# Experts over a block list of two sizes: 83 blocks of 384 choices and 10 of 256 in place of 92 of 384

**Trace summary.** The page is one execution under the profiler, slowest core; times in us unless marked ns, Lnnn a source line. Parts: engine busy times, 40 slices in busy tenths (PEclk is TensorE's granted clock), DMA queues, the critical chain, the costliest instruction groups (busy, mean ns, idle before and its releaser), DMA issues.

```text
span 1545.1 us, 30889 instructions
## 1 busy us (share of the span) xinstructions
PE 1454.5 (94%) x9278; PEld 1409.9 (91%) x9278; DVE 1103.2 (71%) x3112; ACT 964.2 (62%) x2133; POOL 1136.9 (74%) x907
## 2 busy tenths in 40 slices
PE   5899999899991699999999999999999999999996
PEld 4799889799981699999999999999999999999996
DVE  3589999788887466666667676767676767676764
ACT  1578888678871356565656565656566666666663
POOL 2127777677776488878878888878888878887885
PEclk8899999999995799999999999999999999999999
DMA  1356777344533244444444454544444444445453
GB/s 41 117 144 127 151 143 131 79 93 92 97 77 67 70 106 93 106 93 106 93 106 93 106 95 105 95 105 95 105 93 106 95 103 96 105 94 105 94 105 49
DMA packets 171976, 153.64 MB, mean 99 GB/s; under 512 B 56499, under 2 KB 148530, under 8 KB 171811
## 3 DMA queue, kind: packets, MB, share of 16 engines
q0 software_dynamic: 60160, 63.58, 25.9%
q1 hardware_dynamic: 111394, 88.06, 22.0%
q10 hardware_dynamic: 256, 0.02, 0.0%
HBM read 56.90 MB, written 58.49 MB: 75 GB/s over the span
## 4 chain that ended last, share of the span: by engine, by line
PE 66%; issue 0%; DMA 0%; POOL 0%; SPq 0%; DVE 0%; ACT 0%; POOLq 0%
PE ps_hid L1424 31%; PE ps_y L1435 21%; PE ps_y L1437 9%; PE ps_xT L1409 4%; POOL out L1323 0%; DMA xrow<-normalized_tokens,tab 0%; DMA tab<-slot_table 0%; SPq L1292 0%; SPq L1289 0%; DVE xmain_lo L1367 0%; SPq L1297 0%; ACT xmain_hi L1332 0%; DVE xrest_lo L1368 0%; SPq L1287 0%; DVE yrow L1396 0%
## 5 line engine op out<-in xcount | busy, mean ns | idle before, releaser
L1323 POOL DMA_INDIRECT out<-yrow,tab x276 | 438.2, 1588 | 125.1 <-issue 107.1
L1435 PE MATMUL ps_y<-wout,hid_hi 128*128 128x384 f32 x1656 | 483.4, 362 | 0.0
L1311 POOL DMA_INDIRECT xrow<-normalized_tokens,tab x276 | 384.6, 1393 | 96.6 <-issue 72.0
L1388 DVE SCALAR_TENSOR_TENSOR hid_lo<-ps_hid,hid_hi 128x384 fp32r<-128x384 f32 x552 | 307.9, 558 | 198.1 <-ACT hid_hi L1353 198.1
L1437 PE MATMUL ps_y<-wout,hid_lo 128*128 128x192 f32 x1656 | 414.6, 250 | 0.0
L1353 ACT ACTIVATE hid_hi<-ps_hid 128x384 fp32r<-128x384 f32 x552 | 271.7, 492 | 222.2 <-PE ps_hid L1424 222.2
L1437 PEld LDWEIGHTS ps_y<-wout,hid_lo 128*128 128x128 f32 x1656 | 316.4, 191 | 0.0
L1435 PEld LDWEIGHTS ps_y<-wout,hid_hi 128*128 128x128 f32 x1656 | 311.0, 188 | 0.0
L1036 POOL DMA_INDIRECT slot_table<-entry,idx x224 | 224.2, 1001 | 68.1 <-issue 65.6
L1361 ACT ACTIVATE yrow<-ps_y,tab 128x192 f32<-128x192 f32 x276 | 116.5, 422 | 160.3 <-PE ps_y L1437 159.0
L1424 PE MATMUL ps_hid<-xmain_hi,wmain_hi 128*128 128x384 f32 x552 | 187.9, 340 | 2.1 <-DVE xrest_lo L1368 2.1
(11 more groups left out here) (285 smaller groups left out, 2674.0 us busy)
## 6 DMA issues: line engine op xcount, KB each, us to landing
wrest<-wi_rest_all SPq DMA_DIRECT2D x92, 384.0 KB, 3.0
out<-h SPq DMA_DIRECT2D x64, 192.0 KB, 4.7
normalized_tokens<-xn SPq DMA_DIRECT2D x64, 192.0 KB
p<-in_x SPq DMA_DIRECT2D x127, 64.0 KB
wo_all<-in_L_ffn_wo SPq DMA_DIRECT2D x8, 576.0 KB
xrow<-normalized_tokens,tab POOLq DMA_INDIRECT x276, 3.3
out<-yrow,tab POOLq DMA_INDIRECT x276
normalized_tokens<-xn SPq DMA_DIRECT2D x64, 64.0 KB
```

The lines of the kernel that those rows point to most:

```text
L1311: pool.indirect_dma_start(xrow[:, b % 3, j, :], None, xs_dram, bass.IndirectOffsetOnAxis(ap=tab[:, b % 4, j, 0:1].bitcast(I32), axis=0), b ...
L1323: pool.indirect_dma_start(out, bass.IndirectOffsetOnAxis(ap=tab[:, b % 4, j, 0:1].bitcast(I32), axis=0), yrow[:, b % 2, j, :], None, bound ...
L1388: dve.scalar_tensor_tensor(hid[1][:, f, :], ps_h[:, f % 3, 0:TB], 0.0, hid[0][:, f, :].bitcast(F32), ALU.max, ALU.subtract).then_inc(h_lo, 1)
L1435: pe.matmul(ps_y[:, j, 0:2 * D], slots_f[0], wout[:, b % 2, f, :, :].rearrange("p h d -> p (h d)"), start=(f == 0), stop=False)
```

**Timings so far.**

- time, median of 3: 1549.26 us (1547.3 to 1549.73)
- the profiled execution, its span: 1546.81 us, 1545.1 us
- TensorE busy: 1454.5 us, 94%
- VectorE, ScalarE, GpSimd busy: 1103.2, 964.2, 1136.9 us
- TensorE busy, 640 to 900 us of the span: 260.00 of 260.00 us, granted clock 1.00
- block list on VectorE: 498.00 to 504.47 us of the span
- first product of the first block: 518.26 us

**Reference program.**

```
gate, idx = jax.lax.top_k(softmax(logits), 2)      # 2 choices of 8 experts
prio = cumsum(one_hot(idx)) ...                     # place in its expert; over C = 318 per group: dropped
expert_in  = einsum('gsec,gsd->egcd', dispatch, xg) # rows of 192
h          = relu(einsum('egcd,edf->egcf', expert_in, wi))   # 192 -> 768
expert_out = einsum('egcf,efd->egcd', h, wo)                 # 768 -> 192
out        = x + einsum('gsec,egcd->gsd', combine, expert_out)
```

**Patch.** The table is cut into units of 128 choices. The block loop is now 83 blocks of three units and then 10 of two, all operations sized accordingly; an expert's units go to three-unit blocks while there are any, its rest to two-unit blocks. The block list is computed with one block on each partition in place of all blocks on one partition. The ring of table rows has six places in place of four, and rows are gathered three blocks ahead in place of two. The constants for the list are made with the other routing constants and are left out here.

```diff
-NB = (2 * G * S + E * (TB - 1)) // TB
+SUBS = (2 * G * S + E * 127) // 128
+NBIG = SUBS // J - 4
+JM = 2
+TM = 128 * JM
+NMED = max([E] + [(s + min(E, s)) // 2 for s in range(SUBS - J * NBIG + 1)])
+NB = NBIG + NMED
+MAXMED = -(-(SUBS - J * NBIG) // JM)
+NTAB = 6
...
-        self.row = sb("block_row", [1, NB], I32)
-        self.wi_at = sb("block_wi_at", [1, NB], I32)
-        self.wo_at = sb("block_wo_at", [1, NB], I32)
+        self.row = sb("block_row", [128, 1], I32)
+        self.wi_at = sb("block_wi_at", [128, 1], I32)
+        self.wo_at = sb("block_wo_at", [128, 1], I32)
...
         dve.wait_ge(self.route, G * STEPS)
-        step(dve.tensor_tensor(self.more[:], self.spread(self.base[0:1, :], PER_EXPERT), self.thr[:], ALU.is_gt))
-        step(dve.tensor_reduce(self.cum[0][:, 8:16], self.more[:], AX.X, ALU.add))
-        for i, d in enumerate((1, 2, 4)):
-            src, dst = self.cum[i % 2], self.cum[1 - i % 2]
-            step(dve.tensor_tensor(dst[:, 8:16], src[:, 8:16], src[:, 8 - d:16 - d], ALU.add))
-        ends = self.cum[1][:, 8:16].unsqueeze(1).to_broadcast([1, NB, E])
-        step(dve.tensor_tensor(self.ge[:], self.spread(self.num[:], E), ends, ALU.is_ge))
-        step(dve.tensor_reduce(self.eb[:], self.ge[:], AX.X, ALU.add))
-        step(dve.tensor_tensor(self.ge_ends[:], self.ge[:], ends, ALU.mult))
-        step(dve.tensor_reduce(self.cb[:], self.ge_ends[:], AX.X, ALU.max))
-        step(dve.tensor_tensor(self.cb[:], self.num[:], self.cb[:], ALU.subtract))
-        step(dve.tensor_scalar(self.cb[:], self.cb[:], float(TB), None, ALU.mult))
-        step(dve.scalar_tensor_tensor(self.cb[:], self.eb[:], float(ECAP), self.cb[:], ALU.mult, ALU.add))
-        step(dve.tensor_scalar(self.out_lists.row[:], self.cb[:], float(E * ECAP), None, ALU.min))
+        step(dve.tensor_scalar(self.is_big[:], self.num[:], float(NBIG), None, ALU.is_lt), True)
+        step(dve.tensor_tensor(self.more[:], self.spread(self.base[:], PER_EXPERT), self.thr[:, :, J - 1::J], ALU.is_gt))
+        step(dve.tensor_scalar(self.size[:], self.is_big[:], float(TB - TM), float(TM), ALU.mult, ALU.add), True)
+        step(dve.tensor_scalar(self.skip[:], self.is_big[:], -float(TB), float(TB), ALU.mult, ALU.add), True)
+        step(dve.tensor_scalar(self.numb[:], self.is_big[:], float(NBIG), -float(NBIG), ALU.mult, ALU.add), True)
+        step(dve.tensor_reduce(self.big[0][:, 8:16], self.more[:], AX.X, ALU.add))
+        step(dve.tensor_tensor(self.numb[:], self.numb[:], self.num[:], ALU.add), True)
+        for src, dst, d in ((0, 1, 1), (1, 2, 2), (2, 1, 4)):
+            step(dve.tensor_tensor(self.big[dst][:, 8:16], self.big[src][:, 8:16], self.big[src][:, 8 - d:16 - d], ALU.add))
+        step(dve.tensor_scalar(self.left[:], self.big[1][:, 7:15], -1.0, float(NBIG), ALU.mult, ALU.add))
+        step(dve.scalar_tensor_tensor(self.used[:], self.left[:], 0.0, self.big[0][:, 8:16], ALU.max, ALU.min))
+        step(dve.scalar_tensor_tensor(self.rest[:], self.used[:], -float(TB), self.base[:], ALU.mult, ALU.add))
+        step(dve.tensor_tensor(self.over2[:], self.spread(self.rest[:], MAXMED), self.thr[:, :, 0:JM * MAXMED:JM], ALU.is_gt))
+        step(dve.tensor_reduce(self.medium[0][:, 8:16], self.over2[:], AX.X, ALU.add))
+        for src, dst, d in ((0, 1, 1), (1, 2, 2), (2, 1, 4)):
+            step(dve.tensor_tensor(self.medium[dst][:, 8:16], self.medium[src][:, 8:16], self.medium[src][:, 8 - d:16 - d],
+                                   ALU.add))
+        step(dve.tensor_tensor(self.cum[:], self.big[1][:], self.medium[1][:], ALU.subtract), True)
+        step(dve.scalar_tensor_tensor(self.rows[:], self.used[:], self.skip[:], self.rows[:], ALU.mult, ALU.add))
+        step(dve.scalar_tensor_tensor(self.cum[:], self.cum[:], self.is_big[:], self.medium[1][:], ALU.mult, ALU.add))
+        step(dve.tensor_scalar(self.past[:], self.cum[:, 8:16], self.numb[:], None, ALU.is_le), True)
+        step(dve.scalar_tensor_tensor(self.offs[:], self.cum[:, 7:15], self.size[:], self.rows[:], ALU.mult, ALU.subtract))
+        step(dve.tensor_reduce(self.eb[:], self.past[:], AX.X, ALU.add))
+        step(dve.tensor_scalar(self.past[:], self.names[:], self.eb[:], None, ALU.is_equal), True)
+        step(dve.tensor_scalar(self.spill[:], self.eb[:], float(E), float(E * ECAP), ALU.is_ge, ALU.mult))
+        step(dve.tensor_tensor(self.offs[:], self.offs[:], self.past[:], ALU.mult), True)
         step(dve.tensor_scalar(self.eb[:], self.eb[:], float(E - 1), None, ALU.min))
+        step(dve.tensor_reduce(self.at[:], self.offs[:], AX.X, ALU.add))
+        step(dve.scalar_tensor_tensor(self.at[:], self.numb[:], self.size[:], self.at[:], ALU.mult, ALU.subtract))
         dve.tensor_scalar(self.out_lists.wi_at[:], self.eb[:], float(F), None, ALU.mult)
-        dve.tensor_scalar(self.out_lists.wo_at[:], self.eb[:], float(FT * D), None, ALU.mult).then_inc(self.lists_ready, 1)
+        dve.tensor_scalar(self.out_lists.wo_at[:], self.eb[:], float(FT * D), None, ALU.mult)
+        dve.tensor_tensor(self.out_lists.row[:], self.at[:], self.spill[:], ALU.max).then_inc(self.lists_ready, 1)
...
+    def parts(b):
+
+        return J if b < NBIG else JM
+
+    def before(b):
+
+        return sum(parts(i) for i in range(max(b, 0)))
+
+    def gathered(b):
+
+        return 16 * sum(parts(i) for i in range(b % 3, b + 1, 3))
+
+    tab = sb("tab", [128, NTAB, J, 2])
     xrow = sb("xrow", [128, 3, J, DW])
...
         for b in range(NB):
-            row = sp.value_load(lists.row[0:1, b:b + 1], min_val=0, max_val=E * ECAP)
+            row = sp.value_load(lists.row[b:b + 1, 0:1], min_val=0, max_val=E * ECAP)
             if b >= 4:
                 rest(b - 2)
-                sp.wait_ge(added, 48 * (b - 3))
-                sp.wait_ge(y_ready, b - 3)
-            sp.dma_start(tab[:, b % 4, :, :].rearrange("p j w -> p (j w)"),
-                         tab_dram[bass.ds(row, TB), :].rearrange("(p j) w -> p (j w)", j=J)).then_inc(tab_in[b % 4], 16)
+            if b >= NTAB:
+                sp.wait_ge(added, 16 * before(b - NTAB + 1))
+                sp.wait_ge(y_ready, b - NTAB + 1)
+            nj = parts(b)
+            sp.dma_start(tab[:, b % NTAB, 0:nj, :].rearrange("p j w -> p (j w)"),
+                         tab_dram[bass.ds(row, 128 * nj), :].rearrange("(p j) w -> p (j w)", j=nj)).then_inc(tab_in[b % NTAB], 16)
             if b < 2:
...
         def gather(b):
-            pool.wait_ge(tab_in[b % 4], 16 * (b // 4 + 1))
+            pool.wait_ge(tab_in[b % NTAB], 16 * (b // NTAB + 1))
             if b >= 3:
                 pool.wait_ge(x_tr, b - 2)
-            for j in range(J):
+            for j in range(parts(b)):
                 pool.indirect_dma_start(xrow[:, b % 3, j, :], None, xs_dram,
-                                        bass.IndirectOffsetOnAxis(ap=tab[:, b % 4, j, 0:1].bitcast(I32), axis=0),
+                                        bass.IndirectOffsetOnAxis(ap=tab[:, b % NTAB, j, 0:1].bitcast(I32), axis=0),
                                         bounds_check=B * 256 + SPARE - 1, oob_is_err=False).then_inc(x_in[b % 3], 16)
 
         gather(0)
         gather(1)
+        gather(2)
         for b in range(NB):
-            if b + 2 < NB:
-                gather(b + 2)
+            if b + 3 < NB:
+                gather(b + 3)
             pool.wait_ge(y_ready, b + 1)
-            wait(pool, added, 48 * b)
-            for j in range(J):
-                pool.indirect_dma_start(out, bass.IndirectOffsetOnAxis(ap=tab[:, b % 4, j, 0:1].bitcast(I32), axis=0),
+            wait(pool, added, 16 * before(b))
+            for j in range(parts(b)):
+                pool.indirect_dma_start(out, bass.IndirectOffsetOnAxis(ap=tab[:, b % NTAB, j, 0:1].bitcast(I32), axis=0),
                                         yrow[:, b % 2, j, :], None, bounds_check=B * 256 + SPARE - 1, oob_is_err=True,
                                         compute_op=ALU.add).then_inc(added, 16)
-        pool.wait_ge(added, 48 * NB)
+        pool.wait_ge(added, 16 * before(NB))
...
-            act.activation(xmain[0][:], ps_x[:, 0, 0:TB], ACT.Copy)
-            act.activation(xrest[0][:], ps_x[:, 1, 0:TB], ACT.Copy).then_inc(x_hi, 1)
+            act.activation(xmain[0][:, 0:128 * parts(b)], ps_x[:, 0, 0:128 * parts(b)], ACT.Copy)
+            act.activation(xrest[0][:, 0:128 * parts(b)], ps_x[:, 1, 0:128 * parts(b)], ACT.Copy).then_inc(x_hi, 1)
...
+            slots = 128 * parts(b)
+            wait(act, y_mm, before(b))
             for f in range(FT):
                 act.wait_ge(h_mm, FT * b + f + 1)
-                act.activation(hid[0][:, f, :], ps_h[:, f % 3, 0:TB], ACT.Relu).then_inc(h_hi, 1)
+                act.activation(hid[0][:, f, 0:slots], ps_h[:, f % 3, 0:slots], ACT.Relu).then_inc(h_hi, 1)
             if b + 1 < NB:
                 high_wi(b + 1)
                 high_x(b + 1)
                 high_wo(b + 1)
-            wait(act, added, 48 * (b - 1))
```

(93 more changed lines are left out.)

**Predicted.** TensorE was taken to bound the kernel in the expert stage. The terms, blocks, end, block list and scatters, summed as 1549.3 - 25.6 - 1.9 - 0.5 + 4 = 1525 us, range 1519 to 1533 us.

**After the run.** The edit saved 1.7% of the run time.

The kernel after takes 1521.92 us (median of 4 runs, 1520.79 to 1527.89) beside 1549.03 us before (median of 4): 27.1 us less, a ratio of 0.9834 with an interval of 0.9807 to 0.9861. The longest of the four runs, 1527.89 us, had a mean granted clock of 0.926, the other three 0.971 to 0.973. The profiled execution has a span of 1518.7 us, 26.4 us under the 1545.1 us of before.

The account below looks back on a forecast made before the run.

Parts of the forecast that it names:

- The blocks: Expert stage on TensorE: nine blocks of 384 at 11.01 us go, ten of 256 at 7.35 us come; gain 25.6 us.
- The deeper ring: Expert stage gathers: TensorE shows no wait for a gather, so gathering three blocks ahead buys nothing.
- The scatters that end behind TensorE: GpSimd in small blocks: four transfers take 7.2 us, no room beside 7.35 us; 4 us allowed as a loss.
- The end: Last block: one scatter less behind TensorE, 1.6 us and a gap of 0.3 us; gain 1.9 us.
- The block list: List on VectorE, 6.5 us before: four steps of 0.91 us go, some fifteen of about 0.2 us come; gain 0.5 us.
- The way to the other side: Expert stage: weight copies and scatter chain hold a small block at 11.01 us; about 1560 us; chance of slower 0.03.

**Why the prediction was right.**

The forecast was 1525 us, range 1519 to 1533, from a sum of four terms; 1521.9 us was measured. The main cause is the one that was named: TensorE bounds the expert stage and has 269 units of 128 choices to work through in place of 276. With the new block sizes and the new list, on the old ring, the kernel took 1527.8 us beside 1548.0 us before; with the new list and ring alone, on 92 blocks of 384, 1546.8 us. Several terms were sized wrong and their errors partly cancel, so it is in part luck that the total came within 3.1 us.

- **The blocks, forecast as 25.6 us of gain.** Nine blocks of 384 choices, 11.01 us each, were to go and ten small ones of 256 choices, 7.35 us each, to come. A small block took 7.71 us, so the ten cost 3.6 us more than forecast. Its products into ps_hid run at 0.120 us each, close to the 0.117 us forecast, which with 0.05 us in ps_y makes 0.15 us of the 0.36 us. The other 0.2 us TensorE waits at the fourth group of these products, because VectorE comes late to free ps_hid: splitting an expert's weights costs it as much for 256 choices as for 384 (1.36 us for the output weights). With five sixths of one weight split left out in small blocks the block took 7.56 us. This term of the sum was sized by the columns and groups of TensorE alone, which left the fixed work of VectorE per block out. One small block took 0.4 us more than the others, for the same reason. With 75 blocks of 384 and 22 of 256, the same 269 units, the blocks took 4.7 us more, as 10.98 us and 7.71 us a block give.
- **The deeper ring, forecast to bring nothing.** This step missed. It was read from a trace in which TensorE never waited for a gather behind the first; the small blocks, which come 7.7 us apart, made such a wait. With gathers two blocks ahead TensorE waited 1.5 to 1.7 us for rows where the small blocks begin, and with three ahead not at all. Every large block also went from 11.01 to 10.98 us, about 2.2 us over 83 blocks. Half of that came with six places for table rows in place of four; the other half was there with four places too, and its cause stays open. The pace gave back 2.2 of the 3.6 us which the small blocks cost more: from the first transpose of the stage to its last copy into yrow, the result of the last block, it gained 24.05 us.
- **The scatters that end behind TensorE, allowed 4 us.** This term was wrong: they cost nothing. GpSimd did run back to back in small blocks, its scatters starting up to 2 us after VectorE had made their rows, but the last three blocks have no gathers left to issue, so it had caught up: before each of the last three pairs of scatters it sat idle for 3.3 to 4.3 us.
- **The end, forecast as 1.9 us of gain, was 3.0 us.** The scatter that is gone accounts for 1.86 us, from the first scatter to the end of the last (5.27 us before, 3.41 us after). The rest lies between the last scatter and the end of the span, 5.15 us before and 4.02 us after. Its cause stays open: over all traces that stretch was 4.0 to 6.7 us, and in the part of it that differs, 3.5 us before and 2.4 us after, no engine and no DMA engine is busy.
- **The block list, forecast as 0.5 us of gain, brought nothing.** It became 0.68 us shorter, but the stores of the slot table end later than it does: the first table rows were read 3.4 us after the last of these stores was issued, before as after.
- **The way to the other side**, a small block held at 11.01 us by what it doesn't shrink, did not come: the fixed work cost about 0.2 us a block and not 3.7 us.

The terms of the forecast sum to a gain of 24.0 us; the two profiled executions lie 26.4 us apart. The 2.4 us between are the 4 us for scatters that were not needed and 1.1 us more at the end, less 1.6 us in the blocks, 0.5 us of the list and 0.6 us by which the stage before the experts happened to be longer.

The Trainium skill, "TensorE: Matmul & The Clock Gate", section "Back-to-back issue gap", gives N/2.4 + 2.5 ns for the gap of one isolated product with N columns at the full clock. An estimate by it is 109 ns for 256 columns and 162.5 ns for 384. The trace of the kernel after, at granted clock 1.00, has 120 ns and 174 ns (5.23 us over 30 products), about 11 ns more at both.

**What to carry to other kernels.**

Where TensorE is never idle, count the units of work that the static loop must cover in the worst case: a smaller last size of block cut 7 of 276 units, 2.5%, and the stage from its first transpose to the last copy into yrow by 2.4%. Price the smaller block with its fixed work too, on the engines beside the bottleneck: 7.71 us against 7.35 us by columns. A trace without a wait says how deep a prefetch must be for the blocks it has; shorter blocks meet a wait that it did not show.

**What the runs showed of the hardware.**

**A gather on GpSimd waits for a VectorE subtraction with both inputs in SBUF.** In the kernel after, a gather starts while VectorE subtracts the output weights, both inputs in SBUF. Timeline of GpSimd, then of VectorE:

```profile
1470.55 2.25 POOL L1363 DMA_INDIRECT xrow<-normalized_tokens,tab  x1 [0.31 <-issue]
1473.11 1.04 POOL L1363 DMA_INDIRECT xrow<-normalized_tokens,tab  x1 [0.31 <-issue]
```

```profile
1470.47 1.36 DVE L1435 TENSOR_TENSOR wout<-wo_all,wout 128x1152 fp32r<-128x1152 f32 x1
1471.75 0.74 DVE L1453 SCALAR_TENSOR_TENSOR yrow<-ps_y,tab,yrow 128x192 f32<-128x192 f32 x2
```

The gather takes 2.25 us where the next one takes 1.04 us; the difference, 1.2 us, is the time until the subtraction ends at 1471.83 us. Over the expert stage of that trace, from 530 us on, the 84 gathers beside which VectorE ran no subtraction of weights (two inputs in SBUF) took 1.00 to 1.04 us; the 166 that began while one ran took 1.05 to 2.25 us. In a kernel that leaves out five sixths of that subtraction in small blocks, which makes it 0.36 us, the same gather takes 1.1 to 1.7 us (the two gathers of one block):

```profile
1455.26 1.10 POOL L1363 DMA_INDIRECT xrow<-normalized_tokens,tab  x1 [0.30 <-issue]
1456.67 1.04 POOL L1363 DMA_INDIRECT xrow<-normalized_tokens,tab  x1 [0.31 <-issue]
```

The Trainium skill, "SBUF — State Buffer", section "SBUF: two separate sides", calls the port pair of the two engines an exclusive lock, held for the whole instruction, which a VectorE instruction with two SBUF inputs takes against a GpSimd instruction that reads SBUF. The gather reads its row numbers from tab in SBUF, and the trace agrees, with the 1.2 us above.

**The pace of a large block moved by 0.03 us, and the moment at which a copy goes out is not the whole cause.** Before, SyncE waits for the scatters before it reads the next table rows, and the copy of wrest behind them goes out at the start of the ps_hid products. With six places it goes out just behind them, 0.28 us after the transposes begin. SyncE's timeline, before, where the transposes of two blocks begin at 1109.45 and 1120.46 us, and after, where they begin at 1119.45 and 1130.43 us:

```profile
1115.42 0.51 SPq L1289 DMA_DIRECT2D wrest<-wi_rest_all  x1
1126.24 0.49 SPq L1289 DMA_DIRECT2D wrest<-wi_rest_all  x1
```

```profile
1119.73 0.49 SPq L1339 DMA_DIRECT2D wrest<-wi_rest_all  x1
1130.71 0.49 SPq L1339 DMA_DIRECT2D wrest<-wi_rest_all  x1
```

In the block of 11.01 us the 0.03 us are lost over the first products of the second ps_hid group, 0.7 to 1.1 us after that copy was issued; all other distances in the block agree within 0.01 us. But in the kernel with the new sizes on the old ring, where large blocks alternate between 10.98 and 11.01 us, the copy went out 5.77 us behind the transposes in a block of 10.98 us (1110.70 to 1121.68 us) and 5.75 us behind them in the next one of 11.01 us:

```profile
1116.47 0.51 SPq L1339 DMA_DIRECT2D wrest<-wi_rest_all  x1
1127.43 0.49 SPq L1339 DMA_DIRECT2D wrest<-wi_rest_all  x1
```

So the early copy alone doesn't make a block long; what does is open.

**The end behind the last scatter.** From the end of the last scatter on GpSimd to the end of the span the traces have 5.1 and 5.2 us in the two kernels with 92 large blocks, 4.0 to 4.2 us in the three traces with ten small blocks and gathers three ahead, 6.6 and 6.7 us in the two with ten small blocks and gathers two ahead, and 6.4 us in the one with 22 small blocks. The scatters' data is not what differs: the DMA engines fall idle 1.6 to 1.8 us after the last scatter on GpSimd ends in every trace. Then nothing that the profile counts is busy for 3.4 and 3.5 us in the first two, 2.4 us in the three, 4.9 and 5.0 us in the two and 4.7 us in the last. Nothing in the runs explains that stretch; it makes up 2.4 us of the 4.1 us between two kernels with six places that differ only in gathering two or three blocks ahead.
